# The C products of a state-space block issued in pairs, in the two halves of TensorE's rows

## Chip, cores and metric

One Trainium2 chip, one core. The metric is the device time of one execution in microseconds (us): lower is better. The kernel before took 2156.31 us (median of three runs, 2154.25 to 2157.25).

## What is computed

The reference is a block with two layer norms. The first half is a recurrent state-space layer, the second a feed-forward layer with dequantized integer weights. Cut to what matters here:

```
x_proj, z = split(x @ W_in + b_in)            # 512 -> 2 x 1024
xt        = causal depthwise conv of x_proj, width 4
h         = tanh(xt @ A + h)                  # 16 states, one step per token
y         = sigmoid(z) * (h @ C.T + Dp * xt)  # h @ C.T is the C product
x1        = layernorm(x + y @ W_out + b_out)
out       = layernorm(x1 + x1 + 0.5 * ffn(layernorm(x1)))   # ffn: 512 -> 2048 -> 512, silu
```

The input is 8 sequences of 1024 tokens with 512 features. The C product contracts over the 16 states only. To hold float32 accuracy with float16 operands it is done as three products in one: the state is kept as hi, lo and hi again, C as hi, hi and lo, in 3 x 16 = 48 rows of the array's 128.

## The kernel before

**Tiling.** The tokens go in 16 chunks of 64 time steps x 8 sequences = 512 columns. Work is laid out in rounds. In round `R`, four chunks are in flight: chunk `f` gets its `x_proj` and convolution, chunk `m = f-1` its gate, C products and output projection, chunk `b = f-2` its feed-forward layer, chunk `d = f-3` its last norm and the store. Fifteen rounds have a chunk `m` (the first chunk's own is done in `first_rounds`). Each round has a head (the `x_proj` products, the selection of the state, transposes) and then 18 steps `s = 0..17` (`STEPS`). The order of instructions on each engine is written out by hand; engines wait for one another by semaphores.

**A step.** In step `s` TensorE issues, for i = 0..3, the product `fc1(s, i)` (two matmuls, lines 1291 and 1292) and, from step 2 on, `fc2(s-2, i)` (two, lines 1303 and 1304). Between these pairs it puts three matmuls of the gate projection `z_proj` (odd steps) or of the output projection `out_proj` (even steps; lines 1180 to 1182 for both). In step 1 the products are `fc1(1, i)` alone, with `z_proj` behind each but the first and one more at the end; in step 0 they are `fc1(0, i)` alone and `z_proj(0)`, twelve matmuls, follows them.

**The C product** of block e (of 8) is one matmul of 128 x 128 by 128 x 512 (line 1370). It contracts over all 128 rows, with zeros in 80 of them. It stands at the end of step 0 (e = 0) and of step 2e-1 (e = 1..7), ahead of the first `out_proj` matmuls of the next step.

**Banks.** All of `fc1`, `fc2`, the C products ("ch"), and the two small products `u` and `select` of the recurrence rotate through three PSUM banks in the order of issue (`ORDER`, `BANK`). So each product waits for the reader of the product three places earlier (`bank_before`). Readers are VectorE (`fc1_group`, line 916, for i = 1..3; `fc2_add`, lines 927 and 936, for i = 0 and 1, and for i = 2 late) and ScalarE (`fc1_first`, line 541, for i = 0; `fc2_read`, line 570, for the rest). A C product is read by VectorE's `gate_v` (line 955) at the end of the same step: `gy = Dp*xc + ch`. Behind it come the gate product on GpSimd or VectorE (`gate`), the float16 high part (`y_hi`) and low part (`y_lo`), and `out_proj` of that block. `gy` has two slots.

**Others on VectorE.** Convolution steps (lines 846 to 855) are spread over steps 4 to 8; in step 7 one stands between `fc1_group(7, 3)` and `gate_v`. In steps 0 to 3, the residual sum and the statistics of chunk `d` (lines 902 and 868) stand there too. ScalarE also carries the 64 `tanh` steps of the recurrence (line 597), `silu` (554, 555), the gate's `tanh` (615) and norm applications (512).

**SyncE** issues all DMAs. Per round: the store of chunk `d` (after step 6), two loads of the next input, one load of the residual input.

The state comes to rows 0 to 47 of `h3` by ScalarE's `h3_evac` (line 606) in the head of the round; rows 48 to 127 of `h3` and `ct3` are zero from the start. TensorE waits for it at the C product of block 0 only.

Of the kernel before, what the change touches and what calls it, by code (L numbers as in the profile page):

```python
# [32 lines left out]
F32 = mybir.dt.float32  # L33
F16 = mybir.dt.float16
I32 = mybir.dt.int32
ALU = mybir.AluOpType
# [47 lines left out]
STEP_PREP = 14  # L84
STEP_PREP2 = 16
X_LO = {14: (0, 1), 16: (2,), 17: (3,)}

def chain_in_a(s):

# [46 lines left out]

def small_products(s):

    names = [("ch", 0)] if s == 0 else []
    if s % 2 == 1 and s < 2 * KE - 1:  # L140
        names.append(("ch", (s + 1) // 2))
    if s == STEP_U:
        names.append(("u", 0))
    return names
# [13 lines left out]
def seq_block_kernel(nc, xT_d, x_d, win_d, wout_d, q1_d, q2_d, par_d, bout_d, b2_d, a_d, ct_d,  # L158
                     selu_d, selh_d, ident_d, out_d):
    ctx = ExitStack()  # L160
    with ctx:
        def sb(name, shape, dt):
            return ctx.enter_context(nc.sbuf_tensor(name, shape, dt))

        def sem(name):
            return ctx.enter_context(nc.semaphore(name))
# [27 lines left out]
        h_lo = sb("h_lo", [P, T], F16)  # L194
        h3 = sb("h3", [P, TOK], F16)
        gth = sb("gth", [P, TOK], F32)
        gy = sb("gy", [P, 2, TOK], F32)
        y_ring = sb("y_ring", [P, 3, 2, TOK], F16)

        xr = sb("xr", [P, TT, D], F32)  # L200
# [53 lines left out]
        s_hlo = sem("h_lo")  # L254
        s_h_ps = sem("h3_psum")
        s_h3 = sem("h3_ready")
        s_z_ps = sem("z_psum")
        s_th = sem("gate_tanh")
        s_c_ps = sem("ch_psum")
# [45 lines left out]
        def nth(chunk, per, n):  # L305

            return chunk * per + n

        def ran(chunk, n=1):


            return chunk > 0 or (chunk == 0 and n > 0)
# [4 lines left out]
        def gated(s_pool, s_dve, c, e):  # L317

            if e < GATE_POOL:
                return s_pool, nth(c, GATE_POOL, e + 1)  # L320
            return s_dve, nth(c, KE - GATE_POOL, e - GATE_POOL + 1)
# [78 lines left out]
        def _(sp):  # L400
            def load_xT(c, half):
                if half == 0:
                    sp.wait_ge(s_U_ps, nth(c - 1, 1, 1))
                else:
                    sp.wait_ge(s_xhi, nth(c, 4, 2))
                    sp.wait_ge(s_xlo, nth(c, 4, 2))
                sp.dma_start(xT_raw, xT_d[c][:, 2 * half:2 * half + 2, :]).then_inc(s_xraw, 16)
# [44 lines left out]
            sp.dma_start(xr[:, :, :], x_d[0]).then_inc(s_xres_in, 16)  # L452
            for n in range(4, len(PIECES)):
                load_piece(n)
            load_xT(2, 0)
            load_xT(2, 1)

            def body(R):
                if R.has_d:

                    step = 1 if is_last(R.d) else TT
                    for t in range(0, TT, step):
                        sp.wait_ge(s_on, nth(R.d, 4, t + step))
                        sp.dma_start(out_d[R.d][:, t:t + step, :], x1b[:, t:t + step, :]).then_inc(s_out, 16)
                if R.has_next:
                    load_xT(R.r + 1, 0)
                if R.has_m:
                    if ran(R.b):
                        sp.wait_ge(s_x1b, nth(R.b, 4, 4))
                    sp.dma_start(xr[:, :, :], x_d[R.m]).then_inc(s_xres_in, 16)  # L470
                if R.has_next:
                    load_xT(R.r + 1, 1)
# [6 lines left out]
        def _(act):  # L479
# [153 lines left out]
            def y_hi(c, e):  # L633
                act.wait_ge(s_yp, nth(c, GATE_POOL, e + 1))
                if e >= 3 or ran(c - 1):
                    act.wait_ge(*ring_used(c, e))
                nc.scalar.activation(y_ring[:, e % 3, 0, :], gy[:, e % 2, :], ACT.Copy).then_inc(s_yha, 1)

            def body(R):

# [134 lines left out]
        def _(dve):  # L775
# [171 lines left out]
            def gate_v(c, e, src):  # L947

                dve.wait_ge(s_xc, nth(c, 8, e + 1))
                dve.wait_ge(s_c_ps, nth(c, 8, e + 1))  # L950
                if ran(c, e - 1):
                    dve.wait_ge(s_ylo, nth(c, 8, e - 1))
                if e >= 2:
                    dve.wait_ge(*gated(s_yha, s_yhi, c, e - 2))
                nc.vector.scalar_tensor_tensor(heads(gy[:, e % 2, :]), xc[:, e, :, :], dp_sc[:, e:e + 1],
                                               heads(src[:, :]), ALU.mult, ALU.add).then_inc(s_v, 1)

            def gate(c, e, th):

                dve.wait_ge(s_v, nth(c, 8, e + 1))  # L960
                dve.wait_ge(s_th, nth(c, 8, e + 1))
                nc.vector.scalar_tensor_tensor(gy[:, e % 2, :], th, 1.0, gy[:, e % 2, :], ALU.add, ALU.mult)\
                    .then_inc(s_y, 1)

            def y_hi(c, e):
                dve.wait_ge(*gated(s_yp, s_y, c, e))
                if e >= 3 or ran(c - 1):
                    dve.wait_ge(*ring_used(c, e))
                nc.vector.tensor_copy(y_ring[:, e % 3, 0, :], gy[:, e % 2, :]).then_inc(s_yhi, 1)  # L969

            def conv_b(R, a, z):
                if R.has_f:
# [4 lines left out]
            def body(R):  # L977
# [25 lines left out]
                for s in range(STEPS):  # L1003
                    for i in range(KD):
# [18 lines left out]
                        if R.has_m and s % 2 == 0 and GATE_POOL <= s // 2 < KE:  # L1023
                            if i == (2 if s < 2 * KE - 2 else 3):
                                gate(R.m, s // 2, gth[:, :])
                            if i == 3:
                                y_hi(R.m, s // 2)
                    if R.has_m and (s == 0 or (s % 2 == 1 and s < 2 * KE - 1)):
                        gate_v(R.m, (s + 1) // 2, bank(R.m, "ch", (s + 1) // 2))
                    if R.has_d and s == STEP_R2 + TT - 1:  # L1030
                        ln_finish(R.d, 1)
                    if R.has_d and s == STEP_R2 + TT:
# [57 lines left out]
        def _(pool):  # L1090
# [25 lines left out]
            def gate(c, e, th):  # L1116

                pool.wait_ge(s_v, nth(c, 8, e + 1))
                pool.wait_ge(s_th1, nth(c, GATE_POOL, e + 1))
                nc.gpsimd.tensor_tensor(gy[:, e % 2, :], th, gy[:, e % 2, :], ALU.mult).then_inc(s_yp, 1)  # L1120

            def y_lo(c, e):
                pool.wait_ge(*gated(s_yha, s_yhi, c, e))
                nc.gpsimd.tensor_tensor(y_ring[:, e % 3, 1, :], gy[:, e % 2, :], y_ring[:, e % 3, 0, :],  # L1124
                                        ALU.subtract).then_inc(s_ylo, 1)

            def ffn_weights(n):
# [49 lines left out]
        def _(pe):  # L1177
# [187 lines left out]
            def ch_proj(c, e, out, before):  # L1365
                if e == 0:
                    pe.wait_ge(s_h3, nth(c, 1, 1))
                if before:
                    pe.wait_ge(*before)
                nc.tensor.matmul(out[:, :], ct3[:, e * P:(e + 1) * P], h3[:, :],  # L1370
                                 start=True, stop=True).then_inc(s_c_ps, 1)

            def out_proj(c, k, t, before):
                if t == 0:
# [11 lines left out]

            def out_step(R, k, t):
                out_proj(R.m, k, t, (s_r2, nth(R.d, 4, t + 1)) if R.has_d else (s_r, nth(R.b, 4, t + 1)))

            def ch_step(R, e):  # L1390
                ch_proj(R.m, e, bank(R.m, "ch", e), bank_before(R, "ch", e))

            def body(R):

# [23 lines left out]
                if R.has_m:  # L1418
                    for k in range(KD):
                        z_proj(R, 0, k)  # L1420
                    ch_step(R, 0)

                for e in range(1, KE + 1):
                    for i in range(4):
# [11 lines left out]
                            u_select(R.f, bank(R.f, "select", 0), bank_before(R, "select", 0))  # L1436
                    if R.has_m and e == 1:
                        z_proj(R, 1, KD - 1)
                    if R.has_m and e < KE:
                        ch_step(R, e)  # L1440
                    for i in range(4):
                        if R.has_m and 2 <= e < KE:
                            out_step(R, e - 2, i)
# [11 lines left out]
            def first_rounds():  # L1455
# [31 lines left out]
                for k in range(KE):  # L1487
                    if 0 < k < KE - 2:
                        ch_proj(0, k + 2, work[CH_FIRST[(k + 2) % 3]], (s_v, k))
                    for t in range(TT):  # L1490
                        out_proj(0, k, t, (s_th, 8))
                pe.wait_ge(s_v, 8)
                pe.wait_ge(s_wq, Q_POOL)
                pe.wait_ge(s_wq_dve, len(PIECES) - N_FLOAT - Q_POOL)

# [64 lines left out]
```

## Time and profile before

| | |
|---|---|
| median of three runs | 2156.31 us |
| the profiled execution | 2154.14 us |
| its span, first to last instruction | 2151.6 us |
| PE (matmul) busy | 2078.7 us, 97% |
| DVE (VectorE) busy | 1780.0 us, 83% |
| ACT (ScalarE) busy | 1611.8 us, 75% |
| POOL (GpSimd) busy | 1200.5 us, 56% |
| mean granted TensorE clock | 0.992 |

Times in the rows below are counted from the start of the span. A matmul's duration in the trace runs from its start to its modelled end and overlaps the next matmul. The pace of the engine is the distance between two starts. Line numbers are those of the kernel before.

### The profile page before, as it was taken

The numbers are of one execution on the slowest core, as the hardware profiler recorded it, in microseconds if no ns is written. First come the engines' busy times: TensorE is split into PE (matmuls) and PEld (weight loads), VectorE is DVE, ScalarE is ACT, GpSimd is POOL, SyncE is SP. The second block draws the span as 40 slices with busy tenths as digits, with TensorE's granted clock in tenths as the row PEclk, the third lists the DMA queues.
The fourth block names the chain that finished last, engine by engine and source line by source line (L and its number), as shares of the span: only waits on it lengthen the run. The fifth ranks groups of instructions, "written<-read, shape, count | busy, mean of one in ns | idle before, by whom it ended". The sixth has DMA issues, their size and how long they took to land.

```text
span 2151.6 us, 32158 instructions
## 1 busy us (share of the span) xinstructions
PE 2078.7 (97%) x10134; PEld 912.2 (42%) x10134; DVE 1780.0 (83%) x2803; ACT 1611.8 (75%) x3204; POOL 1200.5 (56%) x971
## 2 busy tenths in 40 slices
PE   8899999999999999999999999999999999989977
PEld 3344444444444444444444444444444444434422
DVE  8877887979889788887978889788897978876777
ACT  5677778787787877778787787877778787786565
POOL 0526466473755637467373764637566373765746
PEclk9999999999999999999999999999999999999988
DMA  6400001010000101001010000100001010000000
GB/s 216 155 3 30 11 20 40 1 50 11 30 30 20 40 1 33 28 21 40 1 50 11 30 30 21 34 7 31 30 20 40 1 50 11 21 20 20 21 20 20
DMA packets 15353, 68.15 MB, mean 32 GB/s; under 512 B 1952, under 2 KB 3616, under 8 KB 9936
## 3 DMA queue, kind: packets, MB, share of 16 engines
q1 hardware_dynamic: 15184, 66.10, 8.8%
q8 instruction: 81, 1.33, 0.2%
q14 instruction: 88, 0.72, 0.1%
HBM read 49.32 MB, written 16.78 MB: 31 GB/s over the span
## 4 chain that ended last, share of the span: by engine, by line
PE 76%; DVE 10%; issue 8%; ACT 2%; POOL 2%; DMA 1%; DVEq 0%; SPq 0%; ACTq 0%; POOLq 0%
PE work L1180 9%; PE work L1303 9%; PE work L1181 9%; PE work L1182 9%; PE work L1291 8%; PE work L1292 8%; PE work L1304 8%; PE acc L1180 4%; PE acc L1182 4%; PE acc L1181 4%; DVE ffn_tmp L916 3%; DVE xT_ring L809 2%; DVE zT L936 2%; PE acc L1239 1%; PE work L1252 1%
## 5 line engine op out<-in xcount | busy, mean ns | idle before, releaser
L916 DVE SCALAR_TENSOR_TENSOR ffn_tmp<-work,par,ffn_tmp 128x512 f32<-128x512 f32 x768 | 574.1, 748 | 162.9 <-PE work L1292 130.6
L1114 POOL TENSOR_TENSOR zT<-zT,tmp 128x512 f32<-128x512 f32 x416 | 553.9, 1340 | 124.9 <-ACT tmp L570 121.1
L1107 POOL TENSOR_TENSOR f_ring<-ffn_tmp,f_ring 128x512 f16<-128x512 f32 x256 | 297.2, 1161 | 462.6 <-ACT f_ring L555 462.5
L936 DVE SCALAR_TENSOR_TENSOR zT<-work,par,zT 128x512 f32<-128x512 f32 x544 | 404.0, 746 | 130.1 <-PE work L1304 128.3
L570 ACT ACTIVATE tmp<-work,par 128x512 f32<-128x512 f32 x416 | 284.3, 684 | 256.9 <-PE work L1304 255.6
L1303 PE MATMUL work<-f_ring,q 128*128 128x512 f16 x1024 | 389.8, 381 | 11.1 <-DVE zT L936 1.5
L1291 PE MATMUL work<-nT,q 128*128 128x512 f16 x1024 | 390.2, 381 | 9.4 <-ACT tmp L533 2.5
L1292 PE MATMUL work<-nT,q 128*128 128x512 f16 x1024 | 389.1, 380 | 0.0
L1304 PE MATMUL work<-f_ring,q 128*128 128x512 f16 x1024 | 388.1, 379 | 0.0
L1180 PE MATMUL work<-xT_ring,win 128*128 128x512 f16 x992 | 376.7, 380 | 5.7 <-DVE xT_ring L809 3.5
L1181 PE MATMUL work<-xT_ring,win 128*128 128x512 f16 x992 | 376.1, 379 | 0.0
L1182 PE MATMUL work<-xT_ring,win 128*128 128x512 f16 x992 | 376.0, 379 | 0.0
L597 ACT ACTIVATE h_sb<-h_sb,u_sb 128x1 f32<-128x1 f32 x1024 | 299.9, 293 | 27.9
L1124 POOL TENSOR_TENSOR y_ring<-gy,y_ring 128x512 f16<-128x512 f32 x128 | 149.0, 1164 | 168.6 <-DVE y_ring L969 168.6
L541 ACT ACTIVATE ffn_tmp<-work,par 128x512 f32<-128x512 f32 x256 | 198.1, 774 | 52.7 <-PE work L1292 50.8
L1180 PE MATMUL acc<-wout,y_ring 128*128 128x512 f16 x512 | 194.0, 379 | 5.3 <-POOL y_ring L1124 5.3
L1182 PE MATMUL acc<-wout,y_ring 128*128 128x512 f16 x512 | 194.0, 379 | 0.0
L1181 PE MATMUL acc<-wout,y_ring 128*128 128x512 f16 x512 | 194.0, 379 | 0.0
L851 DVE SCALAR_TENSOR_TENSOR conv_acc<-xp,par,conv_acc 128x512 f32<-128x512 f32 x256 | 188.8, 782 | 0.0
L1303 PEld LDWEIGHTS work<-f_ring,q 128*128 128x128 f16 x1024 | 99.6, 97 | 203.0 <-DVE ffn_tmp L916 44.8
L1291 PEld LDWEIGHTS work<-nT,q 128*128 128x128 f16 x1024 | 100.0, 98 | 177.9 <-DVE ffn_tmp L916 17.8
L554 ACT ACTIVATE ffn_tmp<-ffn_tmp 128x512 f32<-128x512 f32 x256 | 159.2, 622 | 3.5 <-DVE ffn_tmp L916 2.9
(109 smaller groups left out, 2748.0 us busy)
## 6 DMA issues: line engine op xcount, KB each, us to landing
xr<-x_dram SPq DMA_DIRECT2D x16, 1024.0 KB, 4.8
out_dram<-x1b SPq DMA_DIRECT2D x15, 1024.0 KB, 3.8
conv_acc<-xT_dram SPq DMA_DIRECT2D x28, 512.0 KB, 3.8
x1b<-q_dram SPq DMA_DIRECT2D x4, 1024.0 KB, 4.9
ffn_tmp<-q_dram SPq DMA_DIRECT2D x4, 1024.0 KB, 4.9
ffn_tmp<-win_dram SPq DMA_DIRECT2D x2, 1024.0 KB, 9.0
xr<-xT_dram SPq DMA_DIRECT2D x2, 512.0 KB, 5.2
x1b<-win_dram SPq DMA_DIRECT2D x2, 512.0 KB, 6.9
```

The source lines that it names most:

```text
L597: nc.scalar.activation(h_sb[:, t + 1:t + 2], h_sb[:, t:t + 1], ACT.Tanh, bias=u_sb[:, t:t + 1]).then_inc(s_h, 1)
L916: nc.vector.scalar_tensor_tensor(fa[:, s % 2, :], bank(c, "fc1", (s, g))[:, :], col(COL_S1 + KD * s + g), fa[:, s % 2, :], ALU.mult, ALU.a ...
L936: nc.vector.scalar_tensor_tensor(zT[:, m, :], src[:, :], scale, zT[:, m, :], ALU.mult, ALU.add).then_inc(s_zd, 1)
L1107: nc.gpsimd.tensor_tensor(f_ring[:, s % 3, 1, :], fs[:, s % 2, :], f_ring[:, s % 3, 0, :], ALU.subtract).then_inc(s_flo, 1)
L1114: nc.gpsimd.tensor_tensor(zT[:, m, :], zT[:, m, :], tmp[:, m - 2, :], ALU.add).then_inc(s_zp, 1)
L1180: nc.tensor.matmul(out, lhs_hi, rhs_hi, start=start, stop=False)
L1181: nc.tensor.matmul(out, lhs_hi, rhs_lo, start=False, stop=False)
L1182: return nc.tensor.matmul(out, lhs_lo, rhs_hi, start=False, stop=stop)
L1291: nc.tensor.matmul(out, w, nT[:, 0, g, :], start=True, stop=False)
L1292: nc.tensor.matmul(out, w, nT[:, 1, g, :], start=False, stop=True).then_inc(s_p1, 1)
L1303: nc.tensor.matmul(out, w, f_ring[:, k % 3, 0, :], start=True, stop=False)
L1304: nc.tensor.matmul(out, w, f_ring[:, k % 3, 1, :], start=False, stop=True).then_inc(s_p2, 1)
```

## The change

The C products are issued two at a time. A pair sits in the lower and the upper 64 rows of the array (`tile_position` (0, 0) and (64, 0)), each with its own bank. For this, rows 64 to 111 of `ct3` and `h3` hold copies of rows 0 to 47: `ct3` is copied once, `h3` once per round, by DMA. The pairs stand at the end of steps 0, 3, 7 and 11; the places at the end of steps 1, 5, 9 and 13 go away. `gate_v` on VectorE is issued twice at a pair. `gy` gets a third slot, and the waits for a free slot follow it. The C products of the first chunk stay single, but use the lower 64 rows.

```
+CH_PAIR = {0: (0, 1), 3: (2, 3), 7: (4, 5), 11: (6, 7)}
 def small_products(s):
-    names = [("ch", 0)] if s == 0 else []
-    if s % 2 == 1 and s < 2 * KE - 1:
-        names.append(("ch", (s + 1) // 2))
+    names = [("ch", e) for e in CH_PAIR.get(s, ())]
...
-        gy = sb("gy", [P, 2, TOK], F32)
+        gy = sb("gy", [P, 3, TOK], F32)
...
 # SyncE, before the first rounds end
+            sp.wait_ge(s_ct, 2)
+            sp.dma_start(ct3[P // 2:P // 2 + 3 * NS, :], ct3[0:3 * NS, :]).then_inc(s_ct_up, 16)
             load_xT(2, 0)
             load_xT(2, 1)
             def body(R):
+                if R.has_m:
+                    sp.wait_ge(s_h3, nth(R.m, 1, 1))
+                    sp.dma_start(h3[P // 2:P // 2 + 3 * NS, :], h3[0:3 * NS, :]).then_inc(s_h3_up, 16)
...
 # VectorE, gate_v
-                if ran(c, e - 1):
-                    dve.wait_ge(s_ylo, nth(c, 8, e - 1))
-                if e >= 2:
-                    dve.wait_ge(*gated(s_yha, s_yhi, c, e - 2))
+                if e >= 3:
+                    dve.wait_ge(s_ylo, nth(c, 8, e - 2))
+                    dve.wait_ge(*gated(s_yha, s_yhi, c, e - 3))
+                elif ran(c - 1):
+                    dve.wait_ge(s_ylo, nth(c - 1, 8, (7, 8, 6)[e]))
...
-                    if R.has_m and (s == 0 or (s % 2 == 1 and s < 2 * KE - 1)):
-                        gate_v(R.m, (s + 1) // 2, bank(R.m, "ch", (s + 1) // 2))
+                    if R.has_m:
+                        for e in CH_PAIR.get(s, ()):
+                            gate_v(R.m, e, bank(R.m, "ch", e))
...
 # TensorE, first chunk
-                nc.tensor.matmul(out[:, :], ct3[:, e * P:(e + 1) * P], h3[:, :],
-                                 start=True, stop=True).then_inc(s_c_ps, 1)
+                rows = slice(0, P // 2)
+                nc.tensor.matmul(out[:, :], ct3[rows, e * P:(e + 1) * P], h3[rows, :],
+                                 start=True, stop=True, tile_position=(0, 0)).then_inc(s_c_ps, 1)
+
+            def ch_pair(R, pair):
+                if pair[0] == 0:
+                    pe.wait_ge(s_h3, nth(R.m, 1, 1))
+                    pe.wait_ge(s_h3_up, nth(R.m - 1, 16, 16))
+                for e in pair:
+                    before = bank_before(R, "ch", e)
+                    if before:
+                        pe.wait_ge(*before)
+                for n, e in enumerate(pair):
+                    rows = slice(n * P // 2, (n + 1) * P // 2)
+                    nc.tensor.matmul(bank(R.m, "ch", e)[:, :], ct3[rows, e * P:(e + 1) * P], h3[rows, :],
+                                     start=True, stop=True, tile_position=(n * P // 2, 0)).then_inc(s_c_ps, 1)
...
 # TensorE, rounds
-                    ch_step(R, 0)
+                    ch_pair(R, CH_PAIR[0])
...
-                    if R.has_m and e < KE:
-                        ch_step(R, e)
+                    if R.has_m and 2 * e - 1 in CH_PAIR:
+                        ch_pair(R, CH_PAIR[2 * e - 1])
...
 # TensorE, end of the first rounds
+                pe.wait_ge(s_ct_up, 16)
```

In all other places `gy[:, e % 2, :]` becomes `gy[:, e % 3, :]`.

## Rows read from the trace of the kernel before

**Rows 1.** One middle round by engine: stretch, length, busy of each engine, clock.
```profile
1035.00:1164.67 129.67, 128.63 (x638) 56.81 (x635) 109.50 (x175) 100.12 (x200) 74.49 (x60) 1.00 0.07 25
```

**Rows 2.** Timeline of PE, steps 3 and 4: start us, us, engine, line, tiles.
```profile
1063.90 0.38 PE L1370 MATMUL work<-h,ct 128*128 128x512 f16 x1
1064.12 0.38 PE L1180 MATMUL acc<-wout,y_ring 128*128 128x512 f16 x1
...
1066.46 0.39 PE L1291 MATMUL work<-nT,q 128*128 128x512 f16 x1
...
1068.66 0.39 PE L1303 MATMUL work<-f_ring,q 128*128 128x512 f16 x1
```

**Rows 3.** Timeline of DVE, steps 3 and 4.
```profile
1063.67 0.75 DVE L916 SCALAR_TENSOR_TENSOR ffn_tmp<-work,par,ffn_tmp 128x512 f32<-128x512 f32 x1 [0.76 <-PE work L1292]
...
1065.67 0.73 DVE L955 SCALAR_TENSOR_TENSOR gy<-xc,par,work 128x512 f32<-128x512 f32 x1
1066.32 0.38 DVE L875 BATCH_NORM_AGGREGATE mv<-stats 128x2 f32<-128x6 f32 x4
```

**Rows 4.** Timeline of PE around the product `select`, in four column tiles.
```profile
1100.36 0.38 PE L1304 MATMUL work<-f_ring,q 128*128 128x512 f16 x1
1100.67 0.43 PE L1335 MATMUL work<-conv_acc,selu 128*32 128x64 f32 x16
1101.04 0.39 PE L1180 MATMUL work<-xT_ring,win 128*128 128x512 f16 x1
```

**Rows 5.** Timeline of PE: the product `u`, in four column tiles.
```profile
1095.69 1.92 PE L1322 MATMUL work<-xp,a_sb 128*32 128x512 f32 x16
```

**Rows 6.** Timeline of DVE: the convolution step that `u` waits for.
```profile
1094.90 0.74 DVE L855 SCALAR_TENSOR_TENSOR xp<-xp,par,conv_acc 128x512 f32<-128x512 f32 x1
```

**Rows 7.** Timeline of ACT: the state's copy to `h3`.
```profile
1035.26 0.59 ACT L606 ACTIVATE h<-work 48x512 f16<-48x512 f32 x1 [1.67 <-PE work L1348]
```

**Rows 8.** DMA issues: tiles, queue, count, KB each, median us to landing.
```profile
conv_acc<-xT_dram SPq DMA_DIRECT2D x28, 512.0 KB, 3.8
```

**Rows 9.** Timeline of PE, end of step 0 and start of step 2.
```profile
1048.54 0.38 PE L1370 MATMUL work<-h,ct 128*128 128x512 f16 x1
...
1053.28 0.38 PE L1291 MATMUL work<-nT,q 128*128 128x512 f16 x1
```

**Rows 10.** Timeline of DVE, end of step 0.
```profile
1049.10 0.73 DVE L955 SCALAR_TENSOR_TENSOR gy<-xc,par,work 128x512 f32<-128x512 f32 x1
```

**Rows 11.** Timeline of PE, end of step 7 and step 8.
```profile
1089.05 0.38 PE L1370 MATMUL work<-h,ct 128*128 128x512 f16 x1
...
1091.42 0.38 PE L1291 MATMUL work<-nT,q 128*128 128x512 f16 x1
```

**Rows 12.** Timeline of DVE, end of step 7 and step 8.
```profile
1088.82 0.75 DVE L916 SCALAR_TENSOR_TENSOR ffn_tmp<-work,par,ffn_tmp 128x512 f32<-128x512 f32 x1
...
1090.32 0.73 DVE L955 SCALAR_TENSOR_TENSOR gy<-xc,par,work 128x512 f32<-128x512 f32 x1
```

**Rows 13.** Timeline of PE, end of step 9 and step 10.
```profile
1104.07 0.38 PE L1370 MATMUL work<-h,ct 128*128 128x512 f16 x1
...
1106.96 0.39 PE L1303 MATMUL work<-f_ring,q 128*128 128x512 f16 x1
```

**Rows 14.** Timeline of ACT, end of step 9 and step 10.
```profile
1104.27 0.69 ACT L570 ACTIVATE tmp<-work,par 128x512 f32<-128x512 f32 x1 [0.82 <-PE work L1304]
...
1106.13 0.77 ACT L541 ACTIVATE ffn_tmp<-work,par 128x512 f32<-128x512 f32 x1
```

**Rows 15.** Timeline of PE, end of step 11 and step 12.
```profile
1116.72 0.38 PE L1370 MATMUL work<-h,ct 128*128 128x512 f16 x1
...
1119.61 0.39 PE L1303 MATMUL work<-f_ring,q 128*128 128x512 f16 x1
```

**Rows 16.** Timeline of DVE, end of step 11.
```profile
1116.49 0.75 DVE L916 SCALAR_TENSOR_TENSOR ffn_tmp<-work,par,ffn_tmp 128x512 f32<-128x512 f32 x1 [0.76 <-PE work L1292]
```

**Rows 17.** Timeline of ACT, step 12.
```profile
1118.78 0.77 ACT L541 ACTIVATE ffn_tmp<-work,par 128x512 f32<-128x512 f32 x1
```

More of the change, by code:

```diff
@@ L256, in seq_block_kernel @@
         s_h3 = sem("h3_ready")
+        s_h3_up = sem("h3_upper_rows")
+        s_ct_up = sem("ct_upper_rows")
         s_z_ps = sem("z_psum")
@@ L636, in y_hi @@
                     act.wait_ge(*ring_used(c, e))
-                nc.scalar.activation(y_ring[:, e % 3, 0, :], gy[:, e % 2, :], ACT.Copy).then_inc(s_yha, 1)
+                nc.scalar.activation(y_ring[:, e % 3, 0, :], gy[:, e % 3, :], ACT.Copy).then_inc(s_yha, 1)
             def body(R):
@@ L950, in gate_v @@
                 dve.wait_ge(s_c_ps, nth(c, 8, e + 1))
-                if ran(c, e - 1):
-                    dve.wait_ge(s_ylo, nth(c, 8, e - 1))
-                if e >= 2:
-                    dve.wait_ge(*gated(s_yha, s_yhi, c, e - 2))
-                nc.vector.scalar_tensor_tensor(heads(gy[:, e % 2, :]), xc[:, e, :, :], dp_sc[:, e:e + 1],
+                if e >= 3:
[3 more added lines that the diff above has]
+                    dve.wait_ge(s_ylo, nth(c - 1, 8, (7, 8, 6)[e]))
+                nc.vector.scalar_tensor_tensor(heads(gy[:, e % 3, :]), xc[:, e, :, :], dp_sc[:, e:e + 1],
                                                heads(src[:, :]), ALU.mult, ALU.add).then_inc(s_v, 1)
@@ L961, in gate @@
                 dve.wait_ge(s_th, nth(c, 8, e + 1))
-                nc.vector.scalar_tensor_tensor(gy[:, e % 2, :], th, 1.0, gy[:, e % 2, :], ALU.add, ALU.mult)\
+                nc.vector.scalar_tensor_tensor(gy[:, e % 3, :], th, 1.0, gy[:, e % 3, :], ALU.add, ALU.mult)\
                     .then_inc(s_y, 1)
@@ L968, in y_hi @@
                     dve.wait_ge(*ring_used(c, e))
-                nc.vector.tensor_copy(y_ring[:, e % 3, 0, :], gy[:, e % 2, :]).then_inc(s_yhi, 1)
+                nc.vector.tensor_copy(y_ring[:, e % 3, 0, :], gy[:, e % 3, :]).then_inc(s_yhi, 1)
             def conv_b(R, a, z):
@@ L1119, in gate @@
                 pool.wait_ge(s_th1, nth(c, GATE_POOL, e + 1))
-                nc.gpsimd.tensor_tensor(gy[:, e % 2, :], th, gy[:, e % 2, :], ALU.mult).then_inc(s_yp, 1)
+                nc.gpsimd.tensor_tensor(gy[:, e % 3, :], th, gy[:, e % 3, :], ALU.mult).then_inc(s_yp, 1)
             def y_lo(c, e):
                 pool.wait_ge(*gated(s_yha, s_yhi, c, e))
-                nc.gpsimd.tensor_tensor(y_ring[:, e % 3, 1, :], gy[:, e % 2, :], y_ring[:, e % 3, 0, :],
+                nc.gpsimd.tensor_tensor(y_ring[:, e % 3, 1, :], gy[:, e % 3, :], y_ring[:, e % 3, 0, :],
                                         ALU.subtract).then_inc(s_ylo, 1)
@@ L1388, in out_step @@
                 out_proj(R.m, k, t, (s_r2, nth(R.d, 4, t + 1)) if R.has_d else (s_r, nth(R.b, 4, t + 1)))
-            def ch_step(R, e):
-                ch_proj(R.m, e, bank(R.m, "ch", e), bank_before(R, "ch", e))
             def body(R):
```

## The prediction, made blind

> **What bounds the kernel now.** I read the busy shares first, then one round. In a middle round PE is busy for 128.63 of 129.67 us, at a full clock; DVE for 109.50, ACT for 100.12 [rows 1]. PE sets the pace, and only what reaches PE counts. What PE pays is the distance between two starts: 0.216 us for a 512-column matmul (1063.90 to 1064.12, [rows 2]), whatever its rows are used for. The duration beside it, 0.38, runs 0.16 us past the next start. So PE can stand still for up to 0.16 us without showing idle time, and the distance of starts is the view to trust.
>
> Then I looked at the readers of the three rotating banks, since the change issues two C products one after the other. At the end of step 3, the matmuls are: `fc1(3,3)`, `fc2(1,3)`, C product at 1063.90. The DVE read of `fc1(3,3)` starts at 1063.67 and ends at 1064.42 [rows 3]. It had waited 0.76 us for that very product, so DVE was not behind. The read ends 0.52 us after the C product has started. Now this costs nothing: the C product takes the bank before that one, and the next product that needs `fc1(3,3)`'s bank comes only behind three `out_proj` matmuls. At steps 7 and 11 it is the same 0.52 us [rows 12, 16]. The other 14 rounds with a chunk `m` repeat the times to about 0.01 us, but for the first and the last, and there within some tenths.
>
> **The change, part by part.** Names: ch0 to ch7 are the C products, v0 to v7 the DVE reads of them. All times are those of the round in rows 1. A semaphore's hand-over from a reader to PE takes 0.06 us: v2 ends at 1066.40 and PE goes on at 1066.46 [rows 2, 3].
>
> *Stream time.* Eight C products a round take 8 x 0.216 = 1.73 us; four pairs side by side take 0.86. Over 15 rounds that offers 13 us. Here is what it costs.
>
> *Changing the tiling.* No row of before has row tiles. `select` and `u` use four column tiles. `u` puts 16 matmuls of 0.59 us each in 1.92 us, so tiles do run side by side [rows 5]. Into `select`, the distance of starts is 0.31 us instead of 0.216: 0.09 more [rows 4]. I take 0.09 also for the way back. The lower end is 0. The upper end is 0.16, the whole tail of the matmul before. Where PE waits anyway the way in is free: `u` starts at 1095.69, 0.05 after the DVE step that it waits for has ended at 1095.64 [rows 5, 6].
>
> *A rule on this.* The Trainium skill ("TensorEngine Tiling (Array Packing)", Key Properties) says that a change of the tiling mode drains TensorE. The rows show 0.09 us, less than the full tail of 0.16. With a full drain each way the sum below would grow by 0.07 us in step 11 and by nothing at the other pairs, some 1 us in all. The same skill ("TensorE: Matmul & The Clock Gate", Part 3) has row tiles start about 4 ns apart. No row here shows row tiles.
>
> *The copies.* `h3` is written at 1035.26 + 0.59 = 1035.85 [rows 7]; the first C product starts at 1048.54 [rows 9]. Loads ten times as large land in 3.8 us [rows 8], so 12.7 us cover the copy. SyncE's queue gains a wait for `h3` at the start of its round. Behind it stand the store (after step 6) and loads that wait for later steps, so nothing is held up. The `ct3` copy goes past SyncE once, ahead of loads that wait for chunk 1's recurrence: nothing. Had the cover been gone, PE would wait once per round.
>
> *Bank waits, pair by pair.* The second of a pair needs the bank of the product three places earlier. `ch_pair` waits for both banks before it issues either.
>
> Steps 0 and 1 (ch0, ch1). Both banks are long free behind 12 `z_proj` matmuls. The pair starts at 1048.54 + 0.09 = 1048.63, and `fc1(1,0)` follows at + 0.22 + 0.09 = 1048.94. `fc1(1,1)` is then due at 1049.37, but three places before it stands ch0. v0 starts at 1049.10, because DVE has other work first, and ends at 1049.83 [rows 10]; with hand-over, PE goes on at 1049.89. From there 18 matmuls (`fc1` 1 to 3 and four `z_proj` threes) lead to `fc1(2,0)`: 1049.89 + 3.89 = 1053.78. It was 1053.28, with ch1 in front of it [rows 9]. **+0.50**, with ch1's slot already taken out.
>
> Steps 3 and 4 (ch2, ch3). ch3 needs the bank of `fc1(3,3)`: the pair starts at 1064.42 + 0.06 = 1064.48 and ends at + 0.22 + 0.09 = 1064.79. `out_proj` (three) and `fc1(4,0)` (two) follow to 1065.87. `fc2(4,0)`, as I call the `fc2` product of step 4 with i = 0, needs ch2's bank. v2 is late there too, behind the residual and the statistics: it ends at 1066.40 [rows 3]. So PE goes on at 1066.46. Fourteen matmuls later, at 1066.46 + 3.02 = 1069.48, it reaches the `fc2` product with i = 2, which was at 1068.66 [rows 2]. v3 comes at 0.65 us behind v2 (the distance from v2 to the next DVE start, [rows 3]), is over at 1067.05, and keeps nobody waiting. That is +0.82, less ch3's slot in step 5 (0.22): **+0.60**. The two waits that PE had in this stretch are inside this comparison.
>
> Steps 7 and 8 (ch4, ch5). The read of `fc1(7,3)` ends at 1088.82 + 0.75 = 1089.57; the pair starts at 1089.63 and ends at 1089.94. The `fc2` product with i = 0 is due at 1091.02. v4 stands behind a convolution step and ends at 1091.05 [rows 12]; PE goes on at 1091.11. Five matmuls later, at 1092.19, comes `fc1(8,1)`, which was at 1091.42 [rows 11]: **+0.77**. ch5's slot in step 9 should come back, but PE waits in step 10 for ACT's read of `fc1(10,0)`: 1106.13 + 0.77 = 1106.90, PE at 1106.96 [rows 13, 14]. ACT gets there from its read at 1104.27 without a pause, two other operations between. That chain doesn't hang on ch5. PE would be there 0.22 us earlier and wait 0.22 us longer. So nothing comes off.
>
> Steps 11 and 12 (ch6, ch7). The read of `fc1(11,3)` ends at 1117.24 [rows 16]; the pair starts at 1117.29 and ends at 1117.60, where `out_proj` stood at 1116.93: +0.67. v6 isn't late here. In step 12 PE waited for ACT's read of `fc1(12,0)` (1118.78 + 0.77 = 1119.55, PE at 1119.61, [rows 15, 17]), where 13 matmuls from 1116.72 would have brought it at 1119.52. ACT was behind there and gains on a later PE, so these 0.09 go. ch7's slot (0.22) comes off too. **+0.37**.
>
> *DVE and slots.* The number of DVE operations is the same; v1, v3, v5 and v7 move forward by one or two steps. At 0.65 us each they fall into time in which PE is 0.6 to 0.8 us late itself, so DVE is not later against PE than before. The third slot of `gy` removes waits that v never had: v2, v4 and v6 stand directly behind DVE's other work or wait for PE. The new waits for slots are for parts two steps old.
>
> *First chunk.* Eight single C products in 64 rows change the mode back and forth: three together, then five alone, about 6 x 0.19 = 1.1 us at most. Part of it lies in waits for GpSimd. I take 0.5, with ends 0 and 1.1.
>
> **The sum.** 0.50 + 0.60 + 0.77 + 0.37 = 2.24 us per round, x 15 = 33.6; with the first chunk 34 us. On the profiled execution: 2154.1 + 34 = 2188. The median of the runs lies 2.2 us above that execution, so 2190 us, 1.6% slower.
>
> That the halves are side by side hardly matters: at steps 0 and 3 the wait for v0 or v2 hides a second slot of 0.22 us, at step 7 it adds 0.12, at step 11 0.22.
>
> **Rivals.** (a) *The halves run one after the other.* Nothing in the rows shows row tiles overlapping. Then 15 x 0.34 = 5 us more: 2195. (b) *The lost time is partly given back.* PE has other waits for DVE and ACT readers in each round, as in rows 2, 13 and 15, and a later PE could find these readers done. I followed the next wait after each pair; a wait further on of 0.2 us, met by two or three pairs and not renewed by its own short chain, would give back 0.5 to 1 us a round: 2175 to 2182, say 2178. Against it: most such waits are one product, its read, and the next product, which move along. (c) *Later readers cascade.* A late v or a late ACT read makes another wait per pair, 0.1 to 0.2 us each: +9, 2199. (d) *Faster: the stream time decides.* Should the readers of the banks finish before the pairs come, 13 us less 4 x 15 x 0.19 of mode changes, about 2 us remain, and all 13 if the changes are free: 2143 to 2154, say 2146. It takes a DVE read that ends 0.52 us earlier against the C product in three of four places, and v0 too. DVE waited for PE there, so nothing can move it. (e) *No change.* If PE caught up at the end of each round, the time would stay: 2156. But PE is busy through the round's end.
>
> **How the numbers follow.** The forecast has 0.62, (a) 0.10, (b) 0.11, (c) 0.09, (d) 0.05, (e) 0.03. What one can tell from no change is about 0.2%, 4 us. Faster has 0.05, same 0.03, slower 0.92. The forecast's own span is +-6 us: tilings free or full (1 us each way), first chunk (0.5), 0.3 us per round in positions that I read to 0.1. The range takes in (a), (b) and (c): 2175 to 2202.
>
> **What would show it.** Right: the two matmuls of a pair start within 0.02 us at the end of steps 0, 3, 7 and 11; at 3, 7 and 11 the distance from the matmul before is about 0.8 us, and the last release is DVE's line of `fc1_group`; behind the pairs of steps 0 and 3 PE waits 0.5 to 0.6 us for `gate_v`; a middle round lasts 131.9 us instead of 129.67; the copy of `h3` has landed some 8 us before it is needed. Wrong: pairs that start without a wait, a round under 130 us, or a wait for the copy.

## The result, and the profile after

The changed kernel took 2190.44 us (median of four runs, 2189.53 to 2192.72), the kernel before 2155.35 us beside it. The ratio is 1.0163 with a 95% interval of 1.0150 to 1.0177: 1.6% slower. The forecast was 2190, in a range of 2175 to 2202.

A round now lasts 131.92 us. It lasted 129.67 [rows 1]. The product `u`, of which each round has one, marks the rounds. In the timeline of PE of the changed kernel (start us, us, engine, line, operation, tiles) two neighbouring ones are:

```profile
1114.81 1.93 PE L1330 MATMUL work<-xp,a_sb 128*32 128x512 f32 x16
...
1246.73 0.64 PE L1330 MATMUL work<-xp,a_sb 128*32 128x512 f32 x4
```

Fifteen rounds at 2.25 us more make 33.7 of the 35.8 us by which the span grew (2151.6 to 2187.4). Of the other 2.1 us, 1.7 were there before the first of these rounds.

The end of step 3 and the start of step 4, PE first, as [rows 2] answered them before:

```profile
1081.34 0.38 PE L1311 MATMUL work<-f_ring,q 128*128 128x512 f16 x1
1081.56 0.38 PE L1312 MATMUL work<-f_ring,q 128*128 128x512 f16 x1
1082.44 0.39 PE L1392 MATMUL work<-h,ct 64*128 64x512 f16 x2 [0.50 <-DVE ffn_tmp L922]
1082.77 0.39 PE L1188 MATMUL acc<-wout,y_ring 128*128 128x512 f16 x1
...
1084.42 0.38 PE L1311 MATMUL work<-f_ring,q 128*128 128x512 f16 x1 [0.40 <-DVE gy L962]
```

Then DVE, as [rows 3]:

```profile
1081.54 0.75 DVE L922 SCALAR_TENSOR_TENSOR ffn_tmp<-work,par,ffn_tmp 128x512 f32<-128x512 f32 x1 [0.76 <-PE work L1300]
1082.21 0.68 DVE L908 SCALAR_TENSOR_TENSOR x1b<-acc,x1b 128x512 f32<-128x512 f32 x1
1082.93 0.69 DVE L874 BATCH_NORM_STATS2 stats<-x1b 128x6 f32<-128x512 f32 x1
1083.54 1.39 DVE L962 SCALAR_TENSOR_TENSOR gy<-xc,par,work 128x512 f32<-128x512 f32 x2
```

Read them together. The two products of a pair take one row, x2, of 0.39 us: they run side by side. But they start 0.88 us after the matmul before them, where a C product started after 0.22. DVE's read of `fc1(3,3)` (the first DVE row) ends at 1082.29, and only then is the second product's bank free. Behind the pair, PE is due for the `fc2` product with i = 0 at 1083.86 and starts it at 1084.42, when v2, the first of DVE's two reads of the pair, is over. Idle time understates both waits (0.50 and 0.40, against 0.67 and 0.56 by starts), since the matmul before runs on for 0.16 us in the trace.

The same matmul can be found in both traces, and the difference of its two start times can be followed through a round. The steps of this shift, in us (all rounds but the first and last agree within about 0.01):

| place | new | no longer there | sum |
|---|---|---|---|
| steps 0, 1 | change of tiling in and out 0.20, wait for v0 0.52 | ch1's slot 0.22 | +0.50 |
| step 2 | 0.17, 0.02 | a wait, 0.20 | 0.00 |
| steps 3 to 5 | pair 0.78, wait for v2 0.56 | waits 0.18, 0.02, 0.22, 0.08; ch3's slot 0.22 | +0.62 |
| steps 7 to 10 | pair 0.78, wait for v4 0.07, ScalarE's read 0.22 | waits 0.16, 0.02; ch5's slot 0.22 | +0.67 |
| steps 11 to 13 | pair 0.78 | a wait 0.09; ch7's slot 0.22 | +0.48 |

Rows of the changed kernel answer to [rows 9], [rows 11] and [rows 15] at steps 0, 7 and 11. In order of time, the timeline of PE:

```profile
1065.98 0.39 PE L1392 MATMUL work<-h,ct 64*128 64x512 f16 x2
1066.30 0.39 PE L1299 MATMUL work<-nT,q 128*128 128x512 f16 x1
...
1067.26 0.39 PE L1299 MATMUL work<-nT,q 128*128 128x512 f16 x1 [0.36 <-DVE gy L962]
...
1108.17 0.39 PE L1392 MATMUL work<-h,ct 64*128 64x512 f16 x2 [0.50 <-DVE ffn_tmp L922]
...
1136.51 0.39 PE L1392 MATMUL work<-h,ct 64*128 64x512 f16 x2 [0.51 <-DVE ffn_tmp L922]
```

### The profile page after: what moved, and what is told of

Its sections match the earlier page's. It is cut to its first block, busy times and chain, and to the rows that moved or that the text cites. A ratio compares the mean times of both kernels' runs of the same rounds, so it can differ in the third digit from the quotient of the medians.

```text
span 2187.4 us, 32218 instructions
## 1 busy us (share of the span) xinstructions
PE 2083.0 (95%) x10134; PEld 908.4 (42%) x10134; DVE 1771.9 (81%) x2803; ACT 1609.5 (74%) x3204; POOL 1194.3 (55%) x971
## 4 chain that ended last, share of the span: by engine, by line
PE 76%; DVE 10%; issue 7%; ACT 3%; POOL 2%; DMA 1%; DVEq 0%; ACTq 0%; SPq 0%; POOLq 0%
PE work L1311 9%; PE work L1188 8%; PE work L1190 8%; PE work L1189 8%; PE work L1299 8%; PE work L1312 8%; PE work L1300 8%; PE acc L1188 4%; PE acc L1190 4%; PE acc L1189 4%; DVE ffn_tmp L922 3%; DVE xT_ring L815 2%; PE acc L1247 1%; PE work L1260 1%; PE work L1330 1%
## 5 line engine op out<-in xcount | busy, mean ns | idle before, releaser
L1122 POOL TENSOR_TENSOR zT<-zT,tmp 128x512 f32<-128x512 f32 x416 | 547.6, 1324 | 138.3 <-ACT tmp L576 135.7
L1311 PEld LDWEIGHTS work<-f_ring,q 128*128 128x128 f16 x1024 | 99.7, 97 | 206.2 <-issue 35.8
```

Of the source, the lines that this page charges most:

```text
L1122: nc.gpsimd.tensor_tensor(zT[:, m, :], zT[:, m, :], tmp[:, m - 2, :], ALU.add).then_inc(s_zp, 1)
L1311: nc.tensor.matmul(out, w, f_ring[:, k % 3, 0, :], start=True, stop=False)
```

## Experiments

The theory under test: the time goes into waits for banks, because the second product of a pair stands three places behind the product whose bank it takes, with nothing but one `fc2` product and its partner between, and because v0 and v2 are late. Its rivals: the changes of tiling mode, the copies, the order on VectorE, the first chunk. Shifts in a round were read as above.

### The pairs without tiling

```
 # the pair: all 128 rows, no tile_position; no copies, no waits for them
-                    rows = slice(n * P // 2, (n + 1) * P // 2)
-                    nc.tensor.matmul(bank(R.m, "ch", e)[:, :], ct3[rows, e * P:(e + 1) * P], h3[rows, :], ...
+                    nc.tensor.matmul(bank(R.m, "ch", e)[:, :], ct3[:, e * P:(e + 1) * P], h3[:, :], ...
```

> The pairs stay in their places (ends of steps 0, 3, 7, 11), but each product uses all 128 rows as before: no tiling, no copies of C or of the state. Bank-wait theory: the time is lost because the second product of a pair stands one product behind the one whose bank it needs, and because v0 and v2 come late; tiling does nothing for or against it. At steps 0 and 3 the second slot hides in the wait for v0 or v2, at step 7 it adds about 0.04 us, at step 11 0.11 us (0.43 us of stream against 0.22 plus 0.10 for the way back); the first chunk loses its mode changes (-1.9 us). Sum: 2190 us, within 2 of the changed kernel. Tiling theory (changes of the tiling mode and their drains cost the time): back to 2160 or below. Copy theory (the DMA or its wait costs): also back.

Measured: 2194.06 us, ratio 1.0179 (1.0164 to 1.0194); rounds of 132.03. Timeline of PE, step 3:

```profile
1084.48 0.59 PE L1384 MATMUL work<-h,ct 128*128 128x512 f16 x2 [0.50 <-DVE ffn_tmp L917]
1084.91 0.38 PE L1183 MATMUL acc<-wout,y_ring 128*128 128x512 f16 x1
```

The pair now takes 0.43 us instead of 0.32, and it waits as long for the same read. Without any tiling nearly all of the loss is there: 2.36 us per round instead of 2.25. Tiling is not the cause. The total is 4 us over the changed kernel where 2 were allowed for; the rounds make up 1.7 of that. The two profiled executions differ by 5.2 us, and what is not in the rounds lies 1.3 us in the start and 2.2 us late in the span (1977 to 1987 us), at matmuls that run at half their clock; more on such stretches below.

### One tiled product at a time

```
 # ch_proj of the kernel before
-                nc.tensor.matmul(out[:, :], ct3[:, e * P:(e + 1) * P], h3[:, :],
-                                 start=True, stop=True).then_inc(s_c_ps, 1)
+                rows = slice(0, P // 2)
+                nc.tensor.matmul(out[:, :], ct3[rows, e * P:(e + 1) * P], h3[rows, :],
+                                 start=True, stop=True, tile_position=(0, 0)).then_inc(s_c_ps, 1)
```

> The kernel before with one edit: every C product, alone in its old place, uses only the lower 64 rows (no pairs, no copies). It prices the change of tiling mode. Each product pays 0.095 us on the way in and 0.10 on the way back by the rows of the changed kernel: 8 x 15 x 0.20 = 24 us, plus 1.9 in the first chunk, less what the waits behind ch5 and ch6 take up (0.09 each, 15 times): about 2178 us. Bank-wait theory: no new wait for a bank appears. Tiling theory: it would have to reach about the changed kernel's 2190 with half of its mode changes left over, so more than 2190.

Measured: 2172.30 us, ratio 1.0087 (1.0070 to 1.0104); rounds of 130.76. Timeline of PE, step 3:

```profile
1073.57 0.38 PE L1304 MATMUL work<-f_ring,q 128*128 128x512 f16 x1
1073.88 0.39 PE L1371 MATMUL work<-h,ct 64*128 64x512 f16 x1
1074.20 0.39 PE L1180 MATMUL acc<-wout,y_ring 128*128 128x512 f16 x1
```

The product starts 0.31 us after the matmul before it and the next one 0.32 us after it, where 0.216 is the pace. All eight places show 0.20 us for the way in and back, 1.60 us a round. Of this 0.50 us went into waits that were there before (behind steps 1, 3, 7, 9 and 11), more than the two that I had counted. That is most of the 6 us by which the time came out under the expected 2178.

### Both products of a pair in the same half

```
                 for n, e in enumerate(pair):
-                    rows = slice(n * P // 2, (n + 1) * P // 2)
+                    rows = slice(0, P // 2)
...
-                                     start=True, stop=True, tile_position=(n * P // 2, 0)).then_inc(s_c_ps, 1)
+                                     start=True, stop=True, tile_position=(0, 0)).then_inc(s_c_ps, 1)
```

> The changed kernel, but both products of a pair use the lower 64 rows, so they run one after the other. It prices the overlap of the halves. Bank-wait theory: the second slot of 0.22 us hides at steps 0 and 3, shows 0.15 at step 7 and 0.22 at step 11: 15 x 0.37 = 5.5 us, 2196. If the overlap were worth what its stream time says: 60 x 0.216 = 13 us, 2203.

Measured: 2196.25 us, ratio 1.0192 (1.0177 to 1.0207); rounds of 132.26, 0.35 us over the changed kernel. Timeline of PE, step 3:

```profile
1085.39 0.59 PE L1392 MATMUL work<-h,ct 64*128 64x512 f16 x2 [0.51 <-DVE ffn_tmp L922]
1085.91 0.39 PE L1188 MATMUL acc<-wout,y_ring 128*128 128x512 f16 x1
...
1087.37 0.38 PE L1311 MATMUL work<-f_ring,q 128*128 128x512 f16 x1 [0.20 <-DVE gy L962]
```

The pair is 0.20 us longer, and the wait for v2 behind it is 0.20 shorter (idle 0.20 instead of 0.40). So the overlap is real and worth 5 to 6 us out of 13; at steps 0 and 3 a wait hides it.

### The pairs set apart

```
 # steps 3, 7, 11: three out_proj matmuls, the pair, three more, then the products
+                    pair = CH_PAIR.get(2 * e - 1) if R.has_m else None
                     for i in range(4):
-                        if R.has_m and 2 <= e < KE:
+                        if R.has_m and 2 <= e < KE and not (pair and i == 1):
                             out_step(R, e - 2, i)
+                        if pair and i == 0:
+                            ch_pair(R, pair)
+                            out_step(R, e - 2, 1)
...
 # step 1: each z_proj(1, i) directly behind fc1(1, i), not behind fc1(1, i + 1)
```

> The changed kernel with the pairs of steps 3, 7 and 11 issued behind the first three output-projection matmuls of the next step and with the next three right behind the pair, so 0.65 us stand before it and 0.65 us behind it; after the pair of step 0 three gate-projection matmuls move up behind fc1(1,0). The number of matmuls, mode changes and copies is that of the changed kernel. Bank-wait theory: the four new waits go (0.52 to 0.67 us each) and a pair costs 0.095 + 0.216 + 0.10 = 0.41 us against 0.43 before: 2156 to 2162, 1.9 of it in the first chunk. Tiling or copy theory: it stays at 2190.

Measured: 2171.84 us, ratio 1.0080 (1.0065 to 1.0095); rounds of 130.61. Timeline of PE, steps 3 and 4, and in step 8:

```profile
1075.27 0.38 PE L1190 MATMUL acc<-wout,y_ring 128*128 128x512 f16 x1
1075.58 0.39 PE L1392 MATMUL work<-h,ct 64*128 64x512 f16 x2
...
1077.47 0.38 PE L1311 MATMUL work<-f_ring,q 128*128 128x512 f16 x1 [0.32 <-DVE gy L962]
...
1106.74 0.39 PE L1311 MATMUL work<-f_ring,q 128*128 128x512 f16 x1 [0.29 <-DVE ffn_tmp L922]
```

The wait of 0.67 us ahead of the pairs is gone (0.31 between starts is the change of tiling alone), and the wait for v0 with it. With the same matmuls, mode changes and copies, 18.6 of the 35 us came back. That shows the bank waits as the main cause. It is 10 to 16 us short of what was expected. What is left, by the shift: v2 and v3 are late by 0.49 and 0.14 us behind step 3, and at step 8 a wait for VectorE is 0.45 us where it was 0.16. Pairs further back make VectorE's queue late elsewhere.

### The reads of the pair first on VectorE

```
 # set-apart kernel; VectorE, steps 3 and 7, i = 3, ahead of the residual and the convolution step
+                        if R.has_m and s in (3, 7) and i == 3:
+                            for e in CH_PAIR[s]:
+                                gate_v(R.m, e, bank(R.m, "ch", e))
```

> The spaced kernel (2172), with VectorE reading the pairs of steps 3 and 7 ahead of the residual sum, the statistics and the convolution step that stood before these reads. What is left over in the spaced kernel after step 3 is 0.49 and 0.14 us of waits for v2 and v3, after step 7 0.13. If these come from the order on VectorE, they go: up to 0.7 us per round, 2162 to 2166. If VectorE is simply full around steps 3, 4, 7 and 8, the work moved behind makes the next reads late by as much: 2170 to 2174.

Measured: 2189.83 us, ratio 1.0159 (1.0144 to 1.0174); rounds of 131.97: worse by 18 us, outside both expectations. The timeline of DVE shows why, and a row of PE with it:

```profile
1082.17 0.75 DVE L922 SCALAR_TENSOR_TENSOR ffn_tmp<-work,par,ffn_tmp 128x512 f32<-128x512 f32 x1 [0.76 <-PE work L1303]
1083.62 1.41 DVE L962 SCALAR_TENSOR_TENSOR gy<-xc,par,work 128x512 f32<-128x512 f32 x2 [0.70 <-PE work L1395]
1084.95 0.68 DVE L908 SCALAR_TENSOR_TENSOR x1b<-acc,x1b 128x512 f32<-128x512 f32 x1
...
1086.76 0.75 DVE L942 SCALAR_TENSOR_TENSOR zT<-work,par,zT 128x512 f32<-128x512 f32 x1
...
1087.57 0.39 PE L1302 MATMUL work<-nT,q 128*128 128x512 f16 x1 [0.72 <-DVE zT L942]
```

VectorE stood idle for 0.70 us waiting for the pair, in which it had done the residual before, and 0.88 us of wait came up at the next bank. Without slack around steps 3 and 4 its order matters twice: the work behind a blocked instruction is late by the time it blocks.

### The set-apart pairs without tiling

The same edit to the pair as in the first experiment, on the set-apart kernel.

> The spaced kernel with all 128 rows for every C product: no tiling, no copies. It prices the tiled pair where the bank is free in time. With the mode changes as measured, a tiled pair takes 0.095 + 0.216 + 0.10 = 0.41 us and two full products 0.43: 15 x 4 x 0.02 = 1 us slower, less 1 to 2 us in the first chunk: 2171 to 2173. If the overlap of the halves paid as its stream time says: 13 us slower, 2185.

Measured: 2169.32 us, ratio 1.0065 (1.0050 to 1.0080); rounds of 130.67 against 130.61 with tiling. A tiled pair, with its way in and back, is worth 0.05 us per round, under 1 us in all, once the banks are free in time. Its 0.41 us stand against 0.43 for two full products.

### No copies

```
-                    sp.wait_ge(s_h3, nth(R.m, 1, 1))
-                    sp.dma_start(h3[P // 2:P // 2 + 3 * NS, :], h3[0:3 * NS, :]).then_inc(s_h3_up, 16)
...
-                    pe.wait_ge(s_h3_up, nth(R.m - 1, 16, 16))
 # likewise for ct3
```

> The changed kernel without the two DMA copies and without the waits for them. The upper 64 rows of C and of the state stay zero, so the C products of blocks 1, 3, 5 and 7 are zero. Bank-wait theory: the copy of the state lands 1.9 us after its issue and about 11 us before its use, so nothing changes: 2190, within 2. Copy theory: up to 35 us faster.

Measured: 2191.66 us, ratio 1.0164 (1.0148 to 1.0179); rounds of 131.92, as in the changed kernel. In the changed kernel the copy of the state is this row of the DMA issues (tiles, queue, count, KB, us to landing), for the stretch that holds the first of them:

```profile
h<-h SPq DMA_DIRECT2D x1, 48.0 KB, 2.0
```

In a middle round the copy is issued at 1053.23. With the 2.0 us of the row it has landed by about 1055.2, 10.7 us before the pair of step 0 starts at 1065.98. The copies cost nothing in the rounds.

### The third slot alone

The kernel before with `gy` in three slots and the new waits of `gate_v`; C products as before.

> The kernel before with the third slot of gy and its waits alone, C products single and in their old places. The reads v were never held by a slot in the trace: no change, 2155, rounds of 129.67 us. If slots had held them, some tenths of a us per round would go.

Measured: 2156.05 us, ratio 1.0003 (0.9994 to 1.0013); rounds of 129.67. The slot does nothing by itself.

### One group of matmuls moved, in the kernel before

```
                     if R.has_m and e == 1:
-                        z_proj(R, 1, KD - 1)
...
                         products(R, 2 * e, i)
+                        if R.has_m and e == 1 and i == 0:
+                            z_proj(R, 1, KD - 1)
```

> The kernel before, with one group of three gate-projection matmuls (z_proj(1, 3)) moved from the end of step 1, where PE has no bank to wait for, to step 2, behind fc2(0,0), where PE waits four times for a bank, 0.90 us in all. It carries the lesson of the spaced kernel to the kernel before. If the waits of step 2 are the time of VectorE's chain of reads, which starts 0.65 us earlier then, up to 0.65 us per round goes: 2146 to 2152. If the wait moves along with the reads, or ScalarE's gate tanh becomes late: 2155.

Measured: 2159.70 us, ratio 1.0017 (1.0007 to 1.0026); rounds of 129.98, 0.31 us longer. Both theories missed. Timeline of PE, step 2:

```profile
1056.36 0.38 PE L1292 MATMUL work<-nT,q 128*128 128x512 f16 x1
1057.17 0.38 PE L1303 MATMUL work<-f_ring,q 128*128 128x512 f16 x1 [0.44 <-DVE ffn_tmp L916]
```

The three matmuls had been spacing for another product: `fc2(0,0)` takes the bank of `fc1(1,3)`, and without them between it waits 0.60 us. It is the mechanism of the pairs once more, made by taking spacing away instead of adding a product.

### The pair of step 7 undone

```
 # set-apart kernel on all 128 rows
-CH_PAIR = {0: (0, 1), 3: (2, 3), 7: (4, 5), 11: (6, 7)}
+CH_PAIR = {0: (0, 1), 3: (2, 3), 7: (4,), 9: (5,), 11: (6, 7)}
 # a single product stands at the end of its step, as before
```

> The spaced kernel on all 128 rows (2169, rounds of 130.67 us) with the pair of step 7 undone: ch4 at the end of step 7 and ch5 at the end of step 9, as before. By the alignment of its trace with that of before, 0.7 of its 1.0 us per round comes at steps 7 to 10: the pair makes VectorE late for the convolution step that the product u waits for (0.30), the readers of the pair make waits (0.16), and ch5's slot isn't given back because ScalarE's read is what step 10 waits for (0.22). So rounds of 130.0 us and 2159. If the loss is spread over the pairs alike, 0.25 us per round comes back: 2165.

Measured: 2160.05 us, ratio 1.0021 (1.0012 to 1.0030); rounds of 129.95, down from 130.67. The 0.72 us that went are what the shift gave for steps 7 to 10. Three pairs left cost 0.27 us together against single products: where banks and VectorE allow it, a pair is nearly free, and still no gain.

### The first chunk on all rows, and a queue

```
 # first chunk: all 128 rows; the copy of C then has to wait for its last C product
-            sp.wait_ge(s_ct, 2)
+            sp.wait_ge(s_c_ps, 8)
             sp.dma_start(ct3[P // 2:P // 2 + 3 * NS, :], ct3[0:3 * NS, :]).then_inc(s_ct_up, 16)
             load_xT(2, 0)
```

> The changed kernel, with the eight C products of the first chunk on all 128 rows again (the copy of C waits for them). Up to the first round the changed kernel is 1.9 us later than before. If that is the mode changes of the first chunk (three alone between output projections on PE's own time, 0.20 each, and the ones ahead): about 1 us comes back, 2189. If it is only where the slow clock fell in the start: nothing beyond what runs differ by, and the rounds stay at 131.92 us.

Measured: 2198.55 us, ratio 1.0199 (1.0182 to 1.0216), 8 us slower than the changed kernel; its rounds are 131.92 us. The timeline of SyncE's queue:

```profile
104.66 0.60 SPq L457 DMA_DIRECT2D ct<-ct  x1
105.30 6.41 SPq L408 DMA_DIRECT2D conv_acc<-xT_dram  x2
```

In the changed kernel the same two rows start at 93.01 and 93.65. The edit put a late wait ahead of the loads of chunk 2. So the question was still open, and a second kernel moved the copy and its wait behind these loads:

> The kernel of the experiment before (first chunk on all 128 rows) with the copy of C and its wait moved behind the two input loads of chunk 2 in SyncE's queue. That kernel took 2198.6, 8 us more than the changed one, and its loads of chunk 2 left 11.7 us later, behind the wait for the first chunk's C products. If the queue was the cause, the 8 us go and what is left prices the first chunk's mode changes: 2188 to 2191. If the full rows in the first chunk were the cause: 2198 stays.

Measured: 2193.00 us, ratio 1.0173 (1.0156 to 1.0190). The loads start at 93.65 again and 5.6 of the 8 us are gone: the queue was their cause. What is left, 2.6 us over the changed kernel, is not the C products. Followed against the changed kernel through the first chunk, the shift falls by 0.20 us at each of the last three single products, as it should; at the other five no such step shows. From 115 us on it rises by 0.21 us at each of some ten matmuls, which is PE at half its clock.

## Why the prediction was right, and where not

**What bounds the kernel, and the banks: right.** Removing the tiling keeps it; removing the copies or adding only the slot changes nothing; setting the pairs apart takes 18.6 us back.

**The sum came out better than its terms, and that is luck.** Predicted and measured, per round: steps 0 and 1, 0.50 and 0.50; steps 3 to 5, 0.60 and 0.62; steps 7 to 10, 0.77 and 0.67; steps 11 to 13, 0.37 and 0.48. The sum, 2.24, was measured as 2.25, because two terms missed by 0.1 in opposite directions. The total had luck too: the forecast added 34 us to 2156.3, and 35.1 us were added to 2155.35. The terms:

- *Hand-over.* I took 0.06 us from a reader's end to PE everywhere. At the pairs it is 0.15 (1082.29 to 1082.44), and 0.15 also behind v2 (1083.54 + 0.73 = 1084.27 to 1084.42). The kernel without tiling shows the same 0.15 (1084.33 to 1084.48), so the change of tiling adds nothing behind a wait; that part held. In all three places two or three waits stand ahead of the product, at the 0.06 only one. The trace of the kernel before has the longer one as well, and I had not looked for it: a product `fc1` of step 0, with three waits ahead, starts 0.14 us after ScalarE's read has ended (1044.52 + 0.78). Its rows, of the timelines of ACT and of PE, stand below this list. In the rounds of five traces (before, changed, pairs without tiling, set apart, `z_proj` moved) it was 0.05 to 0.06 us behind one wait of the program and 0.14 to 0.15 behind two or three. No run changed the number of waits at one place, so the reason stays argued. It made step 11 0.09 us dearer than predicted, and v2's and v4's ends reached PE later too.
- *Step 8.* I let the later PE carry the wait for VectorE there along unchanged. In fact 0.16 + 0.02 us of waits were given back. The direction was that of rival (b), the size a third of the 0.5 us at which it begins.
- *Step 5.* A wait of 0.08 us before the `fc2` product went away, which I had not followed; the hand-over behind v2 cancelled it.

```profile
1044.52 0.78 ACT L541 ACTIVATE ffn_tmp<-work,par 128x512 f32<-128x512 f32 x1 [0.53 <-PE work L1292]
```

```profile
1045.44 0.38 PE L1291 MATMUL work<-nT,q 128*128 128x512 f16 x1
```

**Tiling.** Predicted at 0.09 each way, measured 0.095 in and 0.10 back. The Trainium skill ("TensorEngine Tiling (Array Packing)", Key Properties) speaks of a drain at each mode change. The single tiled products show 0.20 us for both ways; two full tails would be 0.33. The trace shows less than a full drain by its modelled ends.

**The halves side by side.** Right, and worth as little as predicted: 0.35 us per round against 0.34. The Trainium skill ("TensorE: Matmul & The Clock Gate", Part 3) has row tiles start about 4 ns apart; here the second product starts 3 to 6 ns after the first in all 60 pairs of the changed kernel, which agrees.

**ch5's slot gives nothing back: right.** In step 10 PE waited 0.30 us for ScalarE's read where it had waited 0.09 [rows 13], and by the timelines of ACT and of PE of the changed kernel it goes on 0.05 us behind that read's end (1125.25 + 0.78), as before:

```profile
1125.25 0.78 ACT L547 ACTIVATE ffn_tmp<-work,par 128x512 f32<-128x512 f32 x1
```

```profile
1126.08 0.39 PE L1311 MATMUL work<-f_ring,q 128*128 128x512 f16 x1
```

**The copies and the slot: right**, by the runs above. That VectorE is not later against PE than before held by the table: apart from the waits for v0, v2 and v4, which were forecast, and step 2, where as much came as went, its waits shrink.

**The first chunk: the size missed, the reason too.** I had 0.5 us with ends 0 and 1.1. The changed kernel is 1.7 us later ahead of the first round's pair, but hardly any of that is the change's. The kernel with the third slot alone, whose PE order is that of before, is 2.7 us later there. The granted clock tells them apart (stretch 80 to 100 us: length, busy of PE, PEld, DVE, ACT, POOL, then the clock), before first, then the changed kernel:

```profile
80.00:100.00 20.00, 14.92 (x89) 6.15 (x90) 12.20 (x14) 12.78 (x36) 16.33 (x12) 1.00 0.36 131
```

```profile
80.00:100.00 20.00, 15.49 (x83) 5.64 (x82) 10.61 (x12) 10.98 (x31) 15.40 (x11) 0.91 0.41 136
```

Three of the single tiled products do cost 0.20 us each there, as the shift shows, but shorter waits for GpSimd give it back. The kernel without copies prices this: it has the same tiled products, and its granted clock is 1.00 in this stretch, as in before. Against before its PE is 0.53 us early at 75 us and 0.64 early at 113 us, so nothing is left of the 0.5, and the lower end of 0 was right. What makes the changed kernel late is the stretch at half clock: 1.6 us between 86.5 and 90 us, which some executions have and others have not.

**My fifth experiment's and the z_proj experiment's expectations failed** for a common reason: I followed the product that I wanted to free, and not the one for which the moved work had been cover.

## What to carry to other kernels

Where products rotate through few banks, the matmuls between two uses of a bank are spacing as well as work. Before issuing two products back to back, or moving a matmul away, look for the product as many places earlier as there are banks, and set its reader's end beside the new start; here such waits came to 3.2 us a round, more than three times the 0.86 us that the pairing offered. And price a tiled pair with its way in and back: 0.41 us against 0.43 for two full products of 512 columns leaves nothing to win, even where the banks are free. None of the twelve kernels beats the kernel before. None of them gave these products a fourth bank, which would test the cause without moving a matmul.

## What the runs showed of the hardware

- A 64-row product between 128-row ones costs 0.20 us beyond its slot, split 0.095 and 0.10. Behind a wait the way in adds nothing; column tiles cost the same on the way in [rows 4].
- From the end of a VectorE or ScalarE operation to the start of the matmul that waited for it passed 0.06 us where the program has one wait ahead of the matmul, and 0.15 where it has two or three.
- In the start, PE ran at 1.2 instead of 2.4 GHz for some microseconds between 80 and 100 us in twelve of the fourteen executions profiled, but not in that of before and of the kernel without copies. In the timeline of PE of the changed kernel, behind an idle stretch of 2.44 us and three matmuls:

```profile
85.87 0.38 PE L1188 MATMUL acc<-wout,y_ring 128*128 128x512 f16 x1 [2.44 <-POOL y_ring L1132]
...
87.00 0.63 PE L1189 MATMUL acc<-wout,y_ring 128*128 128x512 f16 x1
87.43 0.63 PE L1190 MATMUL acc<-wout,y_ring 128*128 128x512 f16 x1
```

  The distance is 0.43 us instead of 0.216. The kernel before waited 2.47 us at the same place and kept its clock. Behind the last full rounds there are such stretches too, at other places in each execution. Differences of 1 to 3 us between kernels of this kind should be read by rounds, not by totals.
